# Attention scores from fp32 queries and keys, with the rotation moved from DVE to ACT and POOL

## The edit

`dense` becomes fp32 and keeps one half instead of two. ACT copies the projection out of PSUM into `unturned`, POOL multiplies that by the table into `dense`, and a score block is one fp32 product a row group. DVE has no part in it any more. PE's next projection waits for ACT's copy.

```diff
-        dense = cut("dense", RING * 2 * SIDES * HALVES * T, (...dict(n=RING, a=2, k=SIDES * HALVES)), R32)
-        rot = cut("rot", 2 * 2 * T, ("p (a t) -> p a t", dict(a=2)))
+        dense = cut("dense", RING * SIDES * HALVES * T, (...dict(n=RING, k=SIDES * HALVES)))
+        unturned = cut("unturned", 2 * HALVES * T, ("p (a k t) -> p a k t", dict(a=2, k=HALVES)))
...
-            def low_half(r):
-                pool.wait_ge(a_hi, r + 1)
-                pool.tensor_tensor(slots(r, LO), rot[:, r % 2, :], slots(r, HI).bitcast(F32), ALU.subtract).then_inc(a_lo, 1)
+            def rotate(r):
+                pool.wait_ge(a_qcopied, r + 1)
+                if r // SIDES >= RING:
+                    pool.wait_ge(a_s, 3 * HALVES * (r // SIDES - RING + 1))
+                at = C_TABQ if r % SIDES else C_TABK
+                pool.tensor_tensor(slots(r), unturned[:, r % 2, :, :],
+                                   cst[:, at:at + T].unsqueeze(1).broadcast_to([P, HALVES, T]), ALU.mult).then_inc(a_qk, 1)
...
-            def high_half(r):
-                n = r // SIDES
-                act.wait_ge(a_qk, r + 1)
-                if n >= RING:
-                    act.wait_ge(a_s, 3 * HALVES * (n - RING + 1))
-                act.activation(slots(r, HI), rot[:, r % 2, :], ACT.Copy).then_inc(a_hi, 1)
+            def copy_projected(r):
+                act.wait_ge(a_proj, r + 1)
+                if r >= 2:
+                    act.wait_ge(a_qk, r - 1)
+                act.activation(unturned[:, r % 2, :, :].rearrange("p k t -> p (k t)"), ps[:, project_bank(r), :], ACT.Copy).then_inc(a_qcopied, 1)
...
-            def rotate(r):
-                dve.wait_ge(a_proj, r + 1)
-                if r >= 2:
-                    dve.wait_ge(a_lo, r - 1)
-                at = C_TABQ if r % SIDES else C_TABK
-                dve.tensor_tensor(rot[:, r % 2, :].rearrange("p (k t) -> p k t", k=HALVES),
-                                  ps[:, project_bank(r), :].rearrange("p (k t) -> p k t", k=HALVES),
-                                  cst[:, at:at + T].unsqueeze(1).broadcast_to([P, HALVES, T]), ALU.mult).then_inc(a_qk, 1)
...
-                    pe.wait_ge(a_qk, r)
+                    pe.wait_ge(a_qcopied, r)
...
             def scores(k, dst, keys, queries, signals):
-                for i, (kp, qp) in enumerate(((HI, HI), (HI, LO), (LO, HI))):
-                    for q in range(4):
-                        mm = pe.matmul(dst(q), dense[rows, ring, kp, KEY + j, keys], dense[rows, ring, qp, at:at + 2, queries],
-                                       start=(i == 0), stop=(i == 2))
-                        if i == 2 and q in signals:
-                            mm.then_inc(a_s, 1)
+                for q in range(4):
+                    mm = pe.matmul(dst(q), dense[rows, ring, KEY + j, keys], dense[rows, ring, at:at + 2, queries],
+                                   start=True, stop=True)
+                    if q in signals:
+                        mm.then_inc(a_s, 1)
...
             def first_scores(k):
-                pe.wait_ge(a_lo, SIDES * (k // HALVES) + 2 + k % HALVES)
+                pe.wait_ge(a_qk, SIDES * (k // HALVES) + 2 + k % HALVES)
```

More of the change, by code:

```diff
@@ L78 @@
 C_LIM = C_TAB + 2 * T
-HI, LO = range(2)
 KEY, QUERY = 0, HALVES
@@ L180, in build @@
         gated = cut("gated", 2 * TILE, ("p (a t) -> p a t", dict(a=2)))
-        used[0] = max(used[0], 2 * 2 * TILE + RING * 2 * SIDES * HALVES * T + 2 * 2 * T)
+        used[0] = max(used[0], 2 * 2 * TILE + RING * SIDES * HALVES * T + 2 * HALVES * T)
         wgu = cut("wgu", 2 * HIDDEN, None, R32)
@@ L202, in build @@
         axl = cut("axl", 2 * TILE, ("p (a t) -> p a t", dict(a=2)), R32)
-        dense = cut("dense", RING * 2 * SIDES * HALVES * T, ("p (n a k t) -> p n a k t", dict(n=RING, a=2, k=SIDES * HALVES)), R32)
-        rot = cut("rot", 2 * 2 * T, ("p (a t) -> p a t", dict(a=2)))
+        dense = cut("dense", RING * SIDES * HALVES * T, ("p (n k t) -> p n k t", dict(n=RING, k=SIDES * HALVES)))
+        unturned = cut("unturned", 2 * HALVES * T, ("p (a k t) -> p a k t", dict(a=2, k=HALVES)))
         xn4 = cut("xn4", TILE, ("p (j c) -> p j c", dict(j=TB)))
@@ L276, in steps_at, with slots @@
             return ((0, 1), (2,), (3, 4), (5,))[m]
-        def slots(r, part):
+        def slots(r):
             n, side = r // SIDES, r % SIDES
-            return dense[:, n % RING, part, HALVES * side:HALVES * side + HALVES, :].rearrange("p k t -> p (k t)")
+            return dense[:, n % RING, HALVES * side:HALVES * side + HALVES, :]
         def out_bank(n):
@@ L386, in build @@
         a_s, a_cl, a_p, a_av, a_ot = sem("p3_scores_done"), sem("p3_clipped"), sem("p3_probs_ready"), sem("p3_av_done"), sem("p3_av_copied")
-        a_hi, a_lo = sem("p3_qk_hi_ready"), sem("p3_qk_lo_ready")
+        a_qcopied = sem("p3_qk_copied")
         a_f1, a_fd, a_ftok, a_f2, a_oT, a_wo, resid3 = (sem("p3_out_turned"), sem("p3_denominators"), sem("p3_out_normalised"),
@@ L504, in phase3 @@
                         for p in steps_at(m):
-                            low_half(s * STEPS + p)
+                            rotate(s * STEPS + p)
                     if m == 1 and live(s + 1):
@@ L672, in phase3 @@
                     if live(s):
-                        high_half(s * STEPS + steps_at(m)[0])
+                        copy_projected(s * STEPS + steps_at(m)[0])
                     if live(s - 1):
@@ L676, in phase3 @@
                     if live(s) and m % 2 == 0:
-                        high_half(s * STEPS + steps_at(m)[1])
+                        copy_projected(s * STEPS + steps_at(m)[1])
                     if m == 0 and live(s - 2):
@@ L972, in phase3 @@
                         clip_first(k, 1)
-                    if live(s):
-                        rotate(s * STEPS + steps_at(m)[0])
                     if live(s - 1):
                         clip_second(k)
-                    if live(s) and m % 2 == 0:
-                        rotate(s * STEPS + steps_at(m)[1])
                     if m % 2 == 0 and is_seq(n):
@@ L1277, in scores @@
                 ring, j = k // HALVES % RING, k % HALVES
-                for i, (kp, qp) in enumerate(((HI, HI), (HI, LO), (LO, HI))):
-                    for q in range(4):
-                        rows = slice(SLOT * q, SLOT * q + SLOT)
-                        at = QUERY + HALVES * j
-                        mm = pe.matmul(dst(q), dense[rows, ring, kp, KEY + j, keys], dense[rows, ring, qp, at:at + 2, queries],
-                                       start=(i == 0), stop=(i == 2))
-                        if i == 2 and q in signals:
-                            mm.then_inc(a_s, 1)
+                for q in range(4):
+                    rows = slice(SLOT * q, SLOT * q + SLOT)
+                    at = QUERY + HALVES * j
+                    mm = pe.matmul(dst(q), dense[rows, ring, KEY + j, keys], dense[rows, ring, at:at + 2, queries],
+                                   start=True, stop=True)
+                    if q in signals:
+                        mm.then_inc(a_s, 1)
             def first_scores(k):
-                pe.wait_ge(a_lo, SIDES * (k // HALVES) + 2 + k % HALVES)
+                pe.wait_ge(a_qk, SIDES * (k // HALVES) + 2 + k % HALVES)
                 if k >= 1:
```

## What the kernel has to compute

```python
Q = concat([c_q @ W_UQ, rope(c_q @ W_QR)])      # 8 + 4 columns a head
K = concat([c_kv @ W_UK, rope(x @ W_KR)])
scores = einsum('bhqd,bhkd->bhqk', Q, K)
scores = clip(scores, -80.0, 80.0)
scores = where(causal, scores, -inf)
weights = softmax(scores / sqrt(12))
attn = einsum('bhqk,bhkd->bhqd', weights, V)
```

## Where the time went without the edit

| what | before |
|---|---|
| time, median of 3 runs | 474.17 us (473.36 to 475.55) |
| time of the profiled execution | 474.01 us |
| span of its slowest core | 472.2 us |
| busy: PE, DVE, ACT, POOL | 395.8, 357.2, 244.8, 161.1 us |
| score products (L1282), first to last | 174.9 to 388.7 us |
| share of the chain that ended last: PE, DVE, issue | 49%, 26%, 11% |
| rotation by DVE (L902), 48 of 681 ns | 32.7 us |
| copy by ACT (L630), 48 of 622 ns | 29.8 us |
| low half by POOL (L498), 48 of 1282 ns | 61.4 us |

### Profiler output for the unedited kernel

One profiled execution on the slowest core, in us unless ns is written; L12 is line 12 of the kernel. 1 busy time (PEld: TensorE's weight loads), 2 busy tenths in 40 slices (PEclk: granted clock), 3 DMA queues, 4 the chain that ended last, 5 costly groups with the idle time before them and its releaser, 6 DMA issues.

```text
span 472.2 us, 8761 instructions; the slowest of 8 cores (463.2 to 472.2 us)
## 1 busy us (share of the span) xinstructions
PE 395.8 (84%) x3307; PEld 284.1 (60%) x3307; DVE 357.2 (76%) x905; ACT 244.8 (52%) x393; POOL 161.1 (34%) x171
## 2 busy tenths in 40 slices
PE   3869999866999957888888979889899777999994
PEld 1647777745887945566565657666676544544441
DVE  2498999888888747879789887959778784477783
ACT  3415445422343326757576776747667664344444
POOL 1122443214111433626256482744725430000003
PEclk9979999987999966989899998979989998999998
DMA  7960000000000000000000000000000000000000
GB/s 189 284 242 1 0 2 1 2 0 0 2 0 1 1 1 1 2 1 1 1 2 1 1 1 2 2 1 1 1 1 1 3 2 1 0 2 0 0 1 22
DMA packets 3321, 9.25 MB, mean 20 GB/s; under 512 B 304, under 2 KB 1840, under 8 KB 3024
## 3 DMA queue, kind: packets, MB, share of 16 engines
q1 hardware_dynamic: 3280, 8.70, 6.1%
HBM read 8.43 MB, written 0.26 MB: 18 GB/s over the span
## 4 chain that ended last, share of the span: by engine, by line
PE 49%; DVE 26%; issue 11%; ACT 6%; POOL 3%; DVEq 0%; POOLq 0%; ACTq 0%
PE ps L1308 7%; PE ps L1282 7%; PE ps L1260 5%; PE ps L1363 5%; PE ps L1373 4%; DVE probs_first L930 4%; DVE probs_second L937 3%; PE ps L1146 3%; PE ps L1147 3%; PE ps L1271 3%; ACT xn L363 2%; DVE xn L341 2%; DVE search_halves L1090 2%; PE ps L1185 2%; DVE fh L864 2%
## 5 line engine op out<-in xcount | busy, mean ns | idle before, releaser
L498 POOL TENSOR_TENSOR dense<-rot,dense 128x512 fp32r<-128x512 f32 x48 | 61.4, 1282 | 109.5 <-ACT dense L630 109.4
L616 ACT ACTIVATE probs_first<-probs_first 128x1024 f32<-128x1024 f32 x64 | 67.8, 1059 | 44.2 <-DVE probs_first L930 43.3
L930 DVE SCALAR_TENSOR_TENSOR probs_first<-ps,cst 128x1024 f32<-128x1024 f32 x64 | 76.3, 1216 | 10.4 <-PE ps L1282 10.0
L1282 PE MATMUL ps<-dense 32*128 32x512 f32 (+1 forms) x768 | 53.3, 379 | 17.9 <-DVE probs_first L930 9.9
L937 DVE SCALAR_TENSOR_TENSOR probs_second<-ps,cst 128x1024 f32<-128x1024 f32 x32 | 39.2, 1224 | 28.9 <-PE ps L1282 27.8
L1282 PEld LDWEIGHTS ps<-dense 32*128 32x128 f32 x768 | 32.2, 191 | 32.5 <-issue 16.5
L622 ACT ACTIVATE probs_second<-probs_second 128x1024 f32<-128x1024 f32 x32 | 33.9, 1060 | 30.7 <-DVE probs_second L937 30.7
L1308 PE MATMUL ps<-probs_first,vx 128*32 128x256 f32 x512 | 45.4, 430 | 0.8 <-ACT ot L708 0.8
L330 POOL TENSOR_TENSOR rstd<-vareps,minus_half 128x4 f32<-128x4 f32 x24 | 24.4, 1018 | 56.6 <-DVE vareps L318 56.5
L643 ACT ACTIVATE he<-ps,vec 128x512 f32<-128x512 f32 x32 | 22.0, 687 | 39.0 <-PE ps L1363 39.0
L630 ACT ACTIVATE dense<-rot 128x512 fp32r<-128x512 f32 x48 | 29.8, 622 | 10.3 <-DVE rot L902 9.9
(11 more groups left out here) (172 smaller groups left out, 898.7 us busy)
## 6 DMA issues: line engine op xcount, KB each, us to landing
w1s<-w_dram SPq DMA_DIRECT2D x1, 2048.0 KB, 11.7
w2s<-w_dram SPq DMA_DIRECT2D x1, 2048.0 KB, 16.7
cst<-consts_dram SPq DMA_DIRECT2D x1, 897.5 KB, 8.8
fh<-ints_dram SPq DMA_DIRECT2D x1, 576.0 KB, 16.6
x<-x_in SPq DMA_DIRECT2D x2, 256.0 KB, 6.9
wts<-weights_in_dram SPq DMA_DIRECT2D x1, 448.0 KB, 6.4
out_dram<-yout SPq DMA_DIRECT2D x1, 256.0 KB, 2.3
lat<-latent_dram SPq DMA_DIRECT2D x1, 144.0 KB, 3.2
```

What stands on the lines that cost most here:

```text
L498: pool.tensor_tensor(slots(r, LO), rot[:, r % 2, :], slots(r, HI).bitcast(F32), ALU.subtract).then_inc(a_lo, 1)
L616: act.activation(p, p, ACT.Exp, scale=12.0 ** -0.5).then_inc(a_p, 1)
L930: dve.scalar_tensor_tensor(probs_first[:, k % 2, 2 * pair:2 * pair + 2, :, :].rearrange("p q i t -> p (q i) t"), ps[:, 2 + 2 * pair:4 + 2 ...
L1282: mm = pe.matmul(dst(q), dense[rows, ring, kp, KEY + j, keys], dense[rows, ring, qp, at:at + 2, queries], start=(i == 0), stop=(i == 2))
```

## Timing with the edit

Change in run time: +0.7%.

| what | before | after |
|---|---|---|
| time, median of 8 runs | 474.36 us (473.05 to 475.55) | 477.81 us (476.13 to 478.65) |
| after / before | | 1.007, 95% interval 1.0049 to 1.0092 |
| time of the profiled execution | 474.01 us | 478.65 us |
| span of its slowest core | 472.2 us | 476.9 us |
| first score product, median of the 8 cores | 170.9 us | 167.5 us |

The changed kernel is slower by 0.7%. The scores start 3.4 us earlier, and the steps then take 8.9 us longer. (A typical core loses more than the whole: in the profiled executions the median core's span goes from 467.2 to 474.6 us, over the repeated runs from 467.1 to 472.8 us, but the time is that of the slowest core, which was already at 472.2 us.)

What follows compares the result with a forecast made beforehand. The prediction took the attention hand-over between DVE's clips and TensorE's score products as the bound. Longer products (+11 us) less rotations taken off DVE (-7 us) gave +4 us, 478.5 us, range 467 to 496 us.

Steps and rivals of the forecast that it cites:

- The products cost 0.3 to 0.4 us a step, 10 to 13 us, all of it on the path.: Attention score blocks: 4 fp32 products replacing 12 fp32r ones cost TensorE 10 to 13 us over 32 steps, all on path.
- Rotations off DVE return 5 to 9 us in even steps.: Attention, 16 even steps: removing DVE's rotation that delays the normalisation returns 0.3 to 0.6 us each, 5 to 9 us.
- perhaps 1 us: First tile, which has no clipping to hide rotations behind: taking them off DVE returns perhaps 1 us.
- ACT's copy replaces a copy of the same size, and POOL's product a subtraction of the same size.: Work on ACT and POOL: each new instruction replaces one of the same size; no term in the sum.
- +11 - 7 = +4 us, 478.5 us.: Whole kernel: +11 us from longer products, 7 us returned by rotations off DVE, net +4 us, 478.5 us.

## Review

### Why the prediction had the time and the wrong reason for it

**The main cause.** The kernel is slower because the projection on PE now waits for a copy that stands late in ACT's queue. (In each step PE writes two score blocks, each of which DVE clips; four steps, numbered 0 to 3, make a tile.) From the second tile on the projections share one PSUM bank. DVE used to empty it between two clips; now ACT does, and in even steps its copy comes behind both exponentials of the first score block. PE idles 10.0 us in all before the projections (0.4 us before the change), and the first score blocks of odd steps, which follow the projection on PE, start 0.40 and 0.90 us after the last clip instead of 0.15 us: 1.0 us a tile at the full clock, and over all steps 7.5 to 8.7 us more than 0.15 us each, by core. With the copy alone moved between the two exponentials the wait fell to 0.6 us and the time from 477.81 to 471.31 us, 0.6% under the kernel before. With the rotation moved but the old number of fp32r products the kernel took 477.13 us, the whole loss. The Trainium skill, "Perfetto Trace Analysis", section "Tensor Engine Instruction (MATMUL, LD_WEIGHTS)", says that ACT, DVE and GPSIMD are strict FIFOs; the trace agrees, for the copy at 272.82 us had its data before 270 us (the projection ended at 269.62 us) and began behind the exponential that ran from 271.86 us.

An estimate closes the sum of the score stage. At the full clock a tile loses 1.63 us, 13.0 us in eight tiles. Against that a core is at 1.2 GHz for 8.5 instead of 17.1 us. In the kernel before, 31 first steps of tiles on eight cores, 3.9 a core, took 1.89 us longer each (9.41 against 7.52 us) because of it: 7.3 us for 17.1 us at 1.2 GHz, or 0.43 us for one, so 8.6 us less of it are worth 3.7 us. That leaves 9.3 us; measured, the stage grew by 8.9 us (207.6 to 216.5 us from the first score block to the last). The scores in turn started 3.4 us earlier.

**What the prediction said, step by step.**

- *The products cost 0.3 to 0.4 us a step, 10 to 13 us, all of it on the path.* The size was near: the first block grew by 0.15 to 0.17 us and the second by 0.10 us where they bind, because the pairs do run four abreast (eight halves of 512 columns end in 1.14 us). But first blocks of even steps had slack, so a tile at the full clock lost 0.69 us, 5.5 us over eight tiles. And with the products alone changed the time did not grow (ratio 0.9964, interval 0.9917 to 1.0011): PE held the full clock for longer, 1.7 us at 1.2 GHz instead of 17.1 us in 28 steps. So of this term of +11 us about half stood on the path, and the time does not show it.
- *Rotations off DVE return 5 to 9 us in even steps.* This failed. It was read from one place, where a transposition on PE (the turn back of the normalised values) had waited 0.26 us for DVE; over the whole trace PE's wait there came to 1.5 us for 32 instructions, and it is 0.0 now. With fp32 products and no wait for the copy, four steps take 26.82 us with the rotation off DVE and 26.86 us with it on DVE: 0.04 us a tile, 0.3 us in eight. What the move gave was ahead of the scores, where the prediction put "perhaps 1 us". The first product starts 3.4 us earlier. The stretch to it from the start of DVE's last but one addition of a feed-forward output (L764 in the kernel before) is 18.1 us in the kernel before and with the products alone changed, 13.7 us after the change and 13.8 us with the move alone (medians of the cores), so the move is worth 4.4 us there.
- *ACT's copy replaces a copy of the same size, and POOL's product a subtraction of the same size.* The sizes held: 587 against 622 ns, and 1278 against 1282 ns. This is the step that missed the cause. Equal work does not mean an equal place: the old copy was awaited only by POOL, the new one also holds PE's bank. The diff showed it in one line, PE's wait on the copy's semaphore.
- *+11 - 7 = +4 us, 478.5 us.* The sum came out (477.81 us), but by luck, from two wrong terms: a cost of products that was half as large and that the clock paid back, and a relief in the steps where there was a loss.

The Trainium skill, "FP8 and Floating Point Precision", section "TensorE Precision Notes", gives four passes for a true fp32 product. The trace fits: for 256 more columns the block of four fp32 products takes 1.14 - 0.71 = 0.43 us longer, that of three times four fp32r products 0.97 - 0.63 = 0.34 us, a ratio of 1.26, against an estimate of 4/3 from the four passes if each of the three fp32r products counts one.

**What stays open.** That fewer stretches at 1.2 GHz occur with fp32 products was seen, but why was not isolated; with the move alone, too, they come to less than before (13.7 against 17.1 us). The interval of the products alone includes no change, nine of its ten runs spread from 469.4 to 479.8 us and the tenth took 509.3 us, and the ratio rests on the five from 469.4 to 474.3 us, so whether by themselves they save or cost a little is not settled.

### What to carry to other kernels

When an instruction moves to another engine, look first at what waits for its buffer and at what now stands ahead of it on the new engine: equal duration says nothing about when it ends. A place in the new engine's order where it would idle anyway can be worth more than the move (here 6.5 us for two lines). A wait read at one place of a timeline is to be multiplied only after its total over the trace has been looked up.

### What the hardware showed that was not expected

The granted clock within the attention. Three stretches of the kernel before, on its slowest core: busy us of PE, PEld, DVE, ACT and POOL, each with its count; then the granted clock as a share of 2.4 GHz, the share of DMA, and GB/s.

```profile
281.00:284.50 3.50, 1.89 (x20) 1.48 (x21) 2.78 (x9) 1.71 (x3) 1.60 (x2) 1.00 0.00 0
284.50:287.90 3.40, 3.40 (x36) 2.21 (x37) 2.12 (x4) 2.63 (x3) 0.19 (x1) 0.51 0.01 2
287.90:291.00 3.10, 3.03 (x43) 2.15 (x34) 2.15 (x4) 0.92 (x1) 1.08 (x1) 0.99 0.00 0
```

PE had been busy 1.89 of 3.50 us (it waited for the split of the next tile's input); the clock then stood at 1.2 GHz for a stretch in which PE was never idle. A first step of a tile takes 9.41 us when it falls into such a stretch and 7.52 us at the full clock; 31 of 48 did so before, 8 of 48 after (there 8 third and 8 fourth steps did, too). The Trainium skill, "TensorE: Matmul & The Clock Gate", section "What's actually happening", has two states, 1.2 and 2.4 GHz, with the lower as the default, which activity releases. The trace agrees on the two levels: no other was granted. But the corresponding place after the change kept the full clock:

```profile
281.00:284.00 3.00, 1.26 (x10) 0.34 (x8) 2.28 (x9) 1.81 (x3) 1.27 (x2) 1.00 0.00 0
284.00:288.00 4.00, 3.70 (x52) 2.65 (x52) 2.68 (x4) 2.52 (x3) 0.00 (x0) 1.00 0.00 0
```

PE was busy 1.26 of 3.00 us there, a smaller share, so from these rows the share alone does not tell when the clock falls.

POOL holding up DVE. Ahead of the first scores DVE normalises a tile in four operations. First POOL's product and DVE's normalisation of the kernel before, then the latter after the change, when POOL was idle:

```profile
165.07 2.48 POOL L498 TENSOR_TENSOR dense<-rot,dense 128x512 fp32r<-128x512 f32 x2
165.56 2.60 DVE L341 TENSOR_SCALAR xn<-x,moments,rstd 128x128 f32<-128x128 f32 x4
```
```profile
160.95 1.11 DVE L340 TENSOR_SCALAR xn<-x,moments,rstd 128x128 f32<-128x128 f32 x4 [0.68 <-POOL rstd L329]
```

Four operations took 2.60 us beside POOL and 1.11 us without it; the two that overlap POOL took 0.87 and 1.30 us, the others 0.33 and 0.34 us, and the two long ones end 0.09 us after POOL's two instructions. These 1.5 us are a part of what the move gives ahead of the scores, and were not isolated by a run. The Trainium skill, "SBUF — State Buffer", section "SBUF: two separate sides", says that DVE and GpSimd share a port pair, and that an instruction of either which uses it holds it to its end while the other is blocked; the trace agrees, as those ends show.
